# Causal mask of the turned attention scores: added by VectorE in PSUM instead of by two bf16 products on TensorE

## What was changed

The two bf16 products of a slot are taken out, with the bf16 identity that they read. VectorE gets a new step `mask_turned` that adds the mask, now in f32 and read for both heads and both diagonal blocks, in place in `ps_st`; ScalarE's exponential waits for it (`st_masked`). The second products of the turned scores close their accumulation groups. On VectorE the new step stands first in each slot, ahead of the copying out, the division and the maxima. On TensorE the turned scores (and the class scores ahead of them) come first in each slot, then the scores, then the turning of the maxima.

```diff
--- before.py
+++ after.py
@@ -1733,9 +1733,8 @@
     with ExitStack() as stack:
         m = Memory(nc, stack, "at_")
         ident = m.sb("ident", [P, P])
-        ident16 = m.sb("ident16", [P, P], BF16)
         later_key = m.sb("later_key", [P, KCOL])
-        earlier_query = m.sb("earlier_query", [P, 2, P], BF16)
+        earlier_query = m.sb("earlier_query", [P, P])
         own_head = m.sb("own_head", [AH, AH, DH])
         own_rows = m.sb("own_rows", [P, 2])
         pad = [m.sb(f"pad{b}", [P, 2, 2, 4, 64]) for b in range(2)]
@@ -1759,7 +1758,6 @@
 
         zeroed = m.sem("zeroed")
         ident_done = m.sem("ident_done")
-        ident16_done = m.sem("ident16_done")
         masked = m.sem("masked")
         consts = m.sem("consts")
         class_k_zeroed = m.sem("class_k_zeroed")
@@ -1780,6 +1778,7 @@
         class_done = m.sem("class_done")
         pc_done = m.sem("pc_done")
         st_done = m.sem("st_done")
+        st_masked = m.sem("st_masked")
         exp_done = m.sem("exp_done")
         pv_done = m.sem("pv_done")
         o_out = m.sem("o_out")
@@ -1830,7 +1829,7 @@
         def _(pool):
             nc.gpsimd.memset(ident[:, :], 0.0).then_inc(zeroed, 1)
             nc.gpsimd.memset(later_key[:, :], 0.0).then_inc(zeroed, 1)
-            nc.gpsimd.memset(earlier_query[:, :, :], 0.0).then_inc(zeroed, 1)
+            nc.gpsimd.memset(earlier_query[:, :], 0.0).then_inc(zeroed, 1)
             nc.gpsimd.memset(own_head[:, :, :], 0.0).then_inc(zeroed, 1)
             nc.gpsimd.memset(own_rows[:, :], 1.0).then_inc(zeroed, 1)
             for b in range(2):
@@ -1842,7 +1841,6 @@
             for b in range(2):
                 nc.gpsimd.memset(pad[b][:, 1, :, :, K:K + 1], 1.0).then_inc(ident_done, 1)
             pool.wait_ge(ident_done, 3)
-            nc.gpsimd.tensor_copy(ident16[:, :], ident[:, :]).then_inc(ident16_done, 1)
             steps = Steps(pool, m.sem("pool_high"), 1)
 
             def split(j, c):
@@ -1914,8 +1912,8 @@
                 split(0, c)
             nc.gpsimd.affine_select(out=later_key[:, :], in_=later_key[:, :], compare_op=ALU.is_ge, fill=-1e30,
                                     base=P + 2, pattern=[[-1, KCOL]], channel_multiplier=1).then_inc(masked, 1)
-            nc.gpsimd.affine_select(out=earlier_query[:, :, :], in_=earlier_query[:, :, :], compare_op=ALU.is_ge,
-                                    fill=-1e30, base=0, pattern=[[0, 2], [1, P]], channel_multiplier=-1)\
+            nc.gpsimd.affine_select(out=earlier_query[:, :], in_=earlier_query[:, :], compare_op=ALU.is_ge,
+                                    fill=-1e30, base=0, pattern=[[1, P]], channel_multiplier=-1)\
                 .then_inc(masked, 1)
             for b in range(2):
                 nc.gpsimd.affine_select(out=vdiag[b][:, :, DH:DH + 1], in_=vdiag[b][:, :, DH:DH + 1],
@@ -1985,12 +1983,8 @@
                     nc.tensor.matmul(ps_st[:, hh, 0:2 * P], x[hh][:, KCOL:KCOL + P], x[hh][:, 0:2 * P],
                                      start=True, stop=False)
                 for hh in range(2):
-                    nc.tensor.matmul(ps_st[:, hh, 2 * P:3 * P], x[hh][:, KCOL + P:KCOL + 2 * P], x[hh][:, P:2 * P],
-                                     start=False, stop=False)
-                for hh in range(2):
-                    last = nc.tensor.matmul(
-                        ps_st[:, hh, 0:3 * P].rearrange("p (c t) -> p c t", c=3)[:, 0:3:2, :],
-                        ident16[:, :], earlier_query[:, :, :], start=False, stop=True)
+                    last = nc.tensor.matmul(ps_st[:, hh, 2 * P:3 * P], x[hh][:, KCOL + P:KCOL + 2 * P],
+                                            x[hh][:, P:2 * P], start=False, stop=True)
                 last.then_inc(st_done, 1)
 
             def values(j, jb, r):
@@ -2029,15 +2023,15 @@
 
             def body(i, b):
                 for k in range(R):
-                    if k == 0 and exists(i - 1):
-                        turn_maxima(i - 1, 1 - b)
-                    if exists(i):
-                        scores(i, b, k)
                     j, r = at(i, k, ST_AT)
                     if r == 0 and exists(j):
                         class_scores(j, (b + 1) % 2)
                     if exists(j):
                         scores_turned(j, b ^ (1 if k >= LAG else 0), r)
+                    if exists(i):
+                        scores(i, b, k)
+                    if k == 0 and exists(i - 1):
+                        turn_maxima(i - 1, 1 - b)
                     j, r = at(i, k, PV_AT)
                     if exists(j) and r % 2 == 1:
                         values(j, b ^ (1 if k >= LAG + 1 else 0), r)
@@ -2049,8 +2043,6 @@
 
             for r in range(R - LAG - 1):
                 turn_qk(0, r)
-            pe.wait_ge(ident16_done, 1)
-            pe.wait_ge(masked, 2)
             all_bodies(pe, body)
 
         @block.scalar
@@ -2074,7 +2066,7 @@
                     .then_inc(pc_done, 1)
 
             def exps(j, r):
-                act.wait_ge(st_done, R * j + r + 1)
+                act.wait_ge(st_masked, R * j + r + 1)
                 nc.scalar.activation(pT[r % 4][:, :, :], ps_st[:, :, 0:3 * P], ACT.Exp, scale=QK).then_inc(exp_done, 1)
 
             def body(i, b):
@@ -2133,8 +2125,19 @@
                     qkv[:, bass.ds(2 * j, 2), bank * P:(bank + 1) * P].rearrange("p s (h c) -> p s h c", c=DH),
                     o[:, :, :, 0:DH], over(rd[:, :, :], 3, DH), ALU.mult).then_inc(o_done, 1)
 
+            def mask_turned(j, r):
+                done = R * j + r + 1
+                done = done if isinstance(j, int) else dve.to_reg(done)
+                dve.wait_ge(masked, 2)
+                dve.wait_ge(st_done, done)
+                st = ps_st[:, :, 0:3 * P].rearrange("p h (c t) -> p h c t", c=3)[:, :, 0:3:2, :]
+                nc.vector.tensor_tensor(st, st, over(over(earlier_query[:, :], 1, 2), 1, 2), ALU.add).then_inc(st_masked, 1)
+
             def body(i, b):
                 for k in range(R):
+                    j, r = at(i, k, ST_AT)
+                    if exists(j):
+                        mask_turned(j, r)
                     if k in (0, 4) and exists(i - 2):
                         take_out(i - 2, k // 4)
                     if k in (2, 6) and exists(i - 2):
```

## The program it belongs to

```python
def _L1_attn_ref(x, W_Q, W_K, W_V, W_O):
    ...
    Q, K, V = (proj(W_Q), proj(W_K), proj(W_V))
    cos, sin = _rope_tables(S, D_K)
    Q = _apply_rope(Q, cos, sin)
    K = _apply_rope(K, cos, sin)
    scores = jnp.einsum('bhsd,bhtd->bhst', Q, K) / jnp.sqrt(jnp.float32(D_K))
    causal = jnp.tril(jnp.ones((S, S), dtype=bool))
    scores = jnp.where(causal[None, None], scores, -jnp.inf)
    attn = jax.nn.softmax(scores, axis=-1)
    out = jnp.einsum('bhst,bhtd->bhsd', attn, V)
    out = out.transpose(0, 2, 1, 3).reshape(B, S, D_MODEL)
    return jnp.einsum('bsd,ed->bse', out, W_O)
```

## Baseline

| | |
|---|---|
| time, median of 3 runs | 2383.3 us (2379.25 to 2383.46) |
| the profiled execution: its own time, and its span | 2381.77 us, 2380.0 us |
| TensorE matmul busy in the span | 2076.4 us (87%) |
| VectorE busy | 1838.5 us (77%) |
| ScalarE busy | 1028.7 us (43%) |
| GpSimd busy | 894.7 us (38%) |
| mean granted TensorE clock | 0.925 of full |
| turned scores, first and last product start | 1760.5 and 2118.4 us |

### Profiler output for the unedited kernel

How to read it: one execution, slowest core, us unless ns; L and a number is a source line. 1 busy time by engine, 2 the same in 40 slices (tenths; PEclk the granted TensorE clock), 3 DMA queues, 4 the chain that set the end, 5 groups by cost and what they waited for, 6 DMA issues and landing times. The chain is left out here.

```text
span 2380.0 us, 42172 instructions
## 1 busy us (share of the span) xinstructions
PE 2076.4 (87%) x13616; PEld 1728.5 (73%) x13616; DVE 1838.5 (77%) x4164; ACT 1028.7 (43%) x1843; POOL 894.7 (38%) x1213
## 2 busy tenths in 40 slices
PE   6984988887689999999999999869789999956776
PEld 4653777776579999999999999867666666634443
DVE  4873999999468788899998998768746556537997
ACT  1111333332343455555665555311135445526776
POOL 2455999987214600000000000564544334304554
PEclk9997999999679999999999999969969999968999
DMA  2114000000102244767777775230000000010000
GB/s 62 53 44 190 0 0 0 0 0 1 45 5 103 97 138 157 213 206 213 212 211 214 212 210 162 76 90 0 1 2 3 1 2 1 2 58 9 20 22 21
DMA packets 81776, 181.97 MB, mean 76 GB/s; under 512 B 11599, under 2 KB 48528, under 8 KB 80289
## 3 DMA queue, kind: packets, MB, share of 16 engines
q1 hardware_dynamic: 64544, 153.62, 21.2%
q0 software_dynamic: 6272, 16.85, 2.2%
q10 hardware_dynamic: 10880, 10.49, 1.3%
HBM read 147.02 MB, written 33.64 MB: 76 GB/s over the span
## 5 line engine op out<-in xcount | busy, mean ns | idle before, releaser
L1222 PE MATMUL ex_ps_up<-ex_xThigh,ex_highrouted 128*128 128x256 f32 x1280 | 366.1, 286 | 1.4
L1222 PE MATMUL ex_ps_up<-ex_xTlow,ex_highrouted 128*128 128x256 f32 x1280 | 360.0, 281 | 0.0
L1222 PE MATMUL ex_ps_up<-ex_xThigh,ex_lowrouted 128*128 128x256 f32 x1280 | 359.7, 281 | 0.0
L1193 POOL DMA_INDIRECT xn<-ys_dram,place x66 | 65.1, 986 | 702.5 <-DMA ys_dram<-ex_yrow 682.7
L1222 PEld LDWEIGHTS ex_ps_up<-ex_xThigh,ex_highrouted 128*128 128x128 f32 x1280 | 241.2, 188 | 8.4 <-issue 8.4
L1222 PEld LDWEIGHTS ex_ps_up<-ex_xThigh,ex_lowrouted 128*128 128x128 f32 x1280 | 241.5, 189 | 0.0
L1222 PEld LDWEIGHTS ex_ps_up<-ex_xTlow,ex_highrouted 128*128 128x128 f32 x1280 | 241.2, 188 | 0.0
L1290 ACT ACTIVATE ex_th<-ex_glc 128x256 f32<-128x256 f32 (+1 forms) x228 | 94.4, 414 | 275.5 <-DVE ex_glc L1430 275.5
L2115 DVE CUSTOM_DVE_ANT_0 at_ps_s<-at_ps_s,at_later_key 128x258 f32<-128x258 f32 (+1 forms) x512 | 168.5, 387 | 43.2 <-PE at_ps_s L1957 41.7
L1327 DVE TENSOR_TENSOR ex_lowrouted<-shared_w,ex_highrouted 128x1024 fp32r<-128x1024 f32 x160 | 194.8, 1218 | 0.0
L581 PE MATMUL rec_ps_sk<-rec_T,rec_ident 128*128 128x264 f32 (+1 forms) x480 | 130.3, 433 | 57.5 <-DVE rec_T L719 57.4
(11 more groups left out here) (303 smaller groups left out, 5380.7 us busy)
## 6 DMA issues: line engine op xcount, KB each, us to landing
shared_w<-experts_dram SPq DMA_DIRECT2D x160, 512.0 KB, 4.1
ex_wt<-experts_dram SPq DMA_DIRECT2D x40, 520.0 KB, 3.7
xs_dram<-rec_zero_rows SPq DMA_DIRECT2D x10, 1024.0 KB, 12.2
ex_xrow<-xs_dram SPq DMA_DIRECT2D x40, 256.0 KB, 3.2
ys_dram<-ex_yrow ACTq DMA_DIRECT2D x40, 256.0 KB, 4.4
ex_b<-experts_b_dram SPq DMA_DIRECT2D x41, 128.0 KB, 3.3
tok_xa<-tok_x_dram SPq DMA_DIRECT2D x16, 260.0 KB
tok_xr<-tok_xr_dram SPq DMA_DIRECT2D x16, 256.0 KB, 2.8
```

What stands on the lines that cost most here:

```text
L1193: pool.indirect_dma_start(out=routed[0:n, t % RING, k, :], out_offset=None, in_=ys, in_offset=bass.IndirectOffsetOnAxis(ap=place[k][0:n, t ...
L1222: last = nc.tensor.matmul(ps_up[h % 2][:, w, k, 0:t.cols], w13[part][t.kind][:, h, c, w, k, :], xT[x_part][t.b][:, c, 0:t.cols], start=c = ...
```

## On the chip

Run time went up by 3.0%.

The changed kernel takes 2452.3 us (median of 4 runs, 2449.9 to 2454.0) where the kernel before takes 2381.4 (median of 4 runs, one more than in the table above): slower, with a ratio of 1.0295, 95% interval 1.0281 to 1.0309, some 71 us. The span of the profiled execution is 2450.2 us and its own time 2452.07 us. The tokenizer, the experts and the feed-forward layer keep their lengths. The turned scores' loop, which ran from 1760.5 to 2118.4 us, now runs from 1754.0 to 2190.0: 436 us in place of 358. It starts 6.5 us earlier, as TensorE now takes it first in each slot, and ends 71.6 us later.

What follows compares the result with a forecast made beforehand. TensorE, busy 96%, was taken to set the attention loop's pace, though not alone. Slot gains and losses netted 0.5 us an image, 8 us over 16 images, giving 2391 us, range 2366 to 2418 us.

Steps and rivals of the forecast that it cites:

- the mask would take 0.69 us on VectorE: VectorE's added pass over 128x512 elements of PSUM in each attention slot, set at 0.69 us like the copy of that size.
- 84% was forecast: VectorE's need in each attention slot after the change: 2.39 us, 84% of the slot before the change.
- the chain from turned scores to turned scores: Products about 0.35 us, mask 0.69, exponential 0.81, handovers about 0.2: near 2.05 us; four valueless slots an image lose about 0.4 each.
- 0.55 had been counted: Products at about 0.35 us and handovers at about 0.2 us, in the way from turned scores to the next turned scores.
- The term that came to 8 us in the forecast: One image's attention slots followed through: 22.3 us against 21.8 at full clock, 0.5 us more, 8 us over 16 images.
- copying out and dividing would come to stand behind the mask: On VectorE, work that ran while it was idle comes behind the mask and in front of the maxima; no size of its own.
- the slots with values would win the products' 0.23 us and part of the wait for the maxima: Slots set by TensorE gain 0.23 us each plus part of the weight loads' wait, 25.3 us over 88 slots.
- the walk: One image followed slot by slot through the changed attention loop: 22.3 us against 21.8 us at full clock.
- a TensorE that waits more may be granted less clock: A possible further loss on TensorE in the attention loop, named without a size.
- The way to the other side: The lengthened chain hides behind the slots with values, half of 29 us is kept: 2369 us; faster by over 0.2% had chance 0.33.
- the 29 us of the products: TensorE time saved by removing the two bf16 products: about 0.23 us a slot, 29 us over 128 slots, at best.

## Looking back

### Why the prediction had the direction and missed the size

The prediction said slower by 8 us, 2391 us, in a range up to 2418 us, and gave slower a chance of 0.48; the kernel takes 2452.3 us, 71 us more than before.

The main cause: with the mask on VectorE, TensorE waits at the end of the short slots for the exponential, and in the long slots that follow it often has only the lower clock. (An image is worked in eight slots; in four of them, the long ones, TensorE also multiplies by the values, the other four are short.) Over the attention loop the granted clock fell from 0.93 to 0.76. With otherwise unused products put into TensorE's wait, the clock in the steady stretch (1800 to 2050 us) is 1.00, over the loop it is 0.94, as before the change, and the kernel takes 2408.0 us: 44 of the 71 us come back with the clock. The rest, 27 us, is the longer chain itself: at full clock an image takes 23.92 us with the mask on VectorE and these products, and 22.14 us before, an estimate of 29 us over 16 images.

Point by point:

- That the mask would take 0.69 us on VectorE: right, 0.71 us.
- That VectorE would come near its limit without reaching it (84% was forecast): it is busy 66% of the steady stretch in the changed kernel and 74% where the clock is held. Not the limit.
- That the chain from turned scores to turned scores would be near 2.05 us and cost the short slots 0.4 us each: too small. It is 2.24 us (1948.29 to 1950.53). The mask and the exponential took what was counted for them; the products and handovers took 0.73 us, where 0.55 had been counted (0.55 from the start of the turned scores to the start of the mask, 0.04 from its end to the exponential, 0.14 from there to the next turned scores). And two of an image's four short slots took 1.4 us before, not 1.64 (1910.30 to 1911.68 in the trace of before). At full clock, with unused products in the waits, the four short slots of an image lose 0.5 to 0.8 us each, 2.8 us together. The term that came to 8 us in the forecast is 27 us.
- That copying out and dividing would come to stand behind the mask and delay what waits for them: right in kind, though not at the maxima. Once an image TensorE waits before the class scores for the division, up to 0.9 us, where it did not wait before.
- That the slots with values would win the products' 0.23 us and part of the wait for the maxima: right. At full clock two such slots take 4.17 and 2.81 us where they took 4.41 and 3.15 us; the four of an image win 1.0 us together. So the net is 1.8 us an image, not the 0.5 us that the walk gave.
- That a TensorE that waits more may be granted less clock: said, and left out of the sum. This is the step that failed, and 44 us hang on it. Rows that hint at its price were at hand in the trace of before. In the last 30 us of the loop, where the turned scores waited 0.99 us four times, TensorE ran at 0.67 to 0.83. One long slot in which the clock fell to 0.50 for the last 1.9 us took 5.3 us (1911.68 to 1917.00) where another, at full clock throughout, took 4.4 (1901.10 to 1905.51). In the changed kernel the products of the values and what follows them in such a slot take 5.31 us at the lower clock and 2.85 us at full.
- The way to the other side, that the longer chain hides and half of the 29 us of the products is kept: no, but not because the products are worth nothing. With the mask on VectorE cut to 32 of 512 elements a partition, taking the products out wins 35 us. The mask's own way through VectorE costs more than that.

The runs split the 71 us into steps, each from one kernel to the next:

| from | to | us |
|---|---|---|
| the kernel before, 2381.4 | the new order on TensorE alone, 2390.9 | +9 |
| that | also a step on VectorE over 32 elements a partition (0.20 us) between products and exponential, 2438.0 | +47 |
| that | without the two products, so that most of the mask is left out, 2402.8 | -35 |
| that | the mask on VectorE at full length, 2452.3 | +49 |

Each step contains what the clock does with it. Without the new order, the mask on VectorE gives 2572.4 us.

What in the waits brings the clock down stays open. The sum of TensorE's idle time does not order the clocks: in the steady stretch it is busy 91% at a clock of 1.00 in the kernel with unused products, 94% at 0.86 with the short step and the products both in place, 92% at 0.83 with the short step alone. Six unused products in the waits of this last kernel bring it from 0.83 to 0.96 and from 2402.8 to 2370.8 us.

The Trainium skill, in "TensorE: Matmul & The Clock Gate", section "HAM oscillation — how this bites in real kernels", describes a kernel in which a wait between short bursts of products throttles TensorE again, so that the next burst starts at the lower clock. The trace agrees in kind: 1.00 down to 0.50 after the short slot at 1948 us, back at 1958, and down again after the next. The section tells of it with longer waits, for transfers; here, in the steady stretch of the changed kernel, TensorE never waited longer than 0.94 us, and the measurement decides.

### What to carry to other kernels

Taking work from the busiest engine pays only in the stretches where that engine sets the time; where it then waits for the engine that took the work over, the saving becomes idle time, and with idle time on TensorE can come the lower clock (0.76 here in place of 0.93), which is paid in the next stretch that is bound by TensorE. So walk the new chain through the shortest slot with the handovers as the trace shows them, look at what the clock does after waits of that size in the kernel before, and put a price on it. To tell the clock from the waits, put unused products into the wait: if the granted clock rises and the kernel gets faster with more work, as here by 44 us, it was the clock.

### What was unexpected of the hardware

- Adding work made the kernel faster: 12 unused bf16 products in each of four slots an image brought it from 2452.3 to 2408.0 us, and the clock over the loop from 0.76 to 0.94.
- In the steady stretch of the changed kernel TensorE never waited longer than 0.94 us at once, and yet the granted clock was 0.50 in whole microseconds after a short slot and 0.81 on average. In the kernel before it fell to 0.50 at 1915 us with hardly a wait at all, TensorE having been busy 0.81 or more of each microsecond from 1908 us on.
- The two bf16 products took 0.23 us of TensorE's time where transposes followed them (1906.13 to 1906.36 in the kernel before) and about 0.33 us where the scores followed (1926.69 to 1927.02 in the kernel with only the new order). Over 128 slots that would be 13 us, an estimate, which is of the size of the 9 us that the order costs. The order also brings a wait of 0.8 us for the exponential once an image (8.0 us in the steady stretch), so which of the two makes the 9 us is not shown.
